# Attention products of two x tiles at a time, and count rounds spread evenly, in a two-layer graph kernel

**Trace summary.** One profiled execution on the slowest core, in us unless ns is written; L12 is line 12 of the kernel. 1 busy time (PEld: TensorE's weight loads), 2 busy tenths in 40 slices (PEclk: granted clock), 3 DMA queues, 4 the chain that ended last, 5 costly groups with the idle time before them and its releaser, 6 DMA issues.

```text
span 2498.3 us, 42702 instructions
## 1 busy us (share of the span) xinstructions
PE 2428.6 (97%) x10313; PEld 1685.4 (67%) x10313; DVE 1350.6 (54%) x2633; ACT 1058.1 (42%) x2985; POOL 1604.2 (64%) x1671
## 2 busy tenths in 40 slices
PE   6999999999989999999989999999998999999998
PEld 2755666666589999999976566666554555555554
DVE  8438666655588888888884323333331332332232
ACT  1111000000189999999974110000002566666664
POOL 1277777767377777777735776666713777777774
PEclk9999999999999999999989999999998999999999
DMA  8642334333189999989843212322225999999996
GB/s 301 188 134 55 95 97 108 96 81 83 55 299 325 318 314 318 316 307 327 296 145 99 87 56 75 94 82 81 69 68 168 340 336 344 337 340 344 337 337 235
DMA packets 164480, 505.16 MB, mean 202 GB/s; under 512 B 55800, under 2 KB 61473, under 8 KB 164132
## 3 DMA queue, kind: packets, MB, share of 16 engines
q0 software_dynamic: 95664, 354.41, 42.2%
q1 hardware_dynamic: 54449, 143.18, 17.8%
q10 hardware_dynamic: 14256, 6.14, 1.1%
HBM read 424.00 MB, written 79.54 MB: 202 GB/s over the span
## 4 chain that ended last, share of the span: by engine, by line
PE 91%; DMA 3%; POOL 2%; DVE 2%; issue 1%; DVEq 0%; ACT 0%; ACTq 0%; SPq 0%; POOLq 0%
PE banks L962 32%; PE banks L1000 23%; PE banks L1024 11%; PE banks L1020 11%; PE banks L847 7%; PE banks L678 3%; PE banks L868 1%; POOL q_fill L1397 1%; PE banks L863 1%; DMA big<-q_fill 1%; PE banks L671 1%; POOL big L1410 1%; PE banks L689 1%; DVE big L1606 1%; DVE ring L1478 1%
## 5 line engine op out<-in xcount | busy, mean ns | idle before, releaser
L1435 POOL DMA_INDIRECT ring<-xr_table,row_idx x704 | 667.0, 947 | 307.9 <-PE banks L1000 99.1
L1410 POOL DMA_INDIRECT big<-k_table,row_idx x700 | 683.4, 976 | 275.2 <-issue 203.3
L1214 ACT ACTIVATE work<-work,wE 128x125 f32<-128x125 f32 x1760 | 553.5, 388 | 37.2 <-DVE work L1874 22.6
L962 PE MATMUL banks<-work 128*125 128x384 f32 x1440 | 497.2, 488 | 0.0
L1000 PE MATMUL banks<-ring,work 128*125 128x193 f32 x2816 | 471.9, 327 | 7.6 <-ACT work L1214 7.6
L1000 PEld LDWEIGHTS banks<-ring,work 128*125 128x125 f32 x2816 | 465.5, 188 | 7.8 <-issue 7.8
L1891 DVE TENSOR_TENSOR big<-big,banks 125x772 f32 x440 | 421.6, 958 | 65.3 <-PE banks L1000 56.4
L1756 DVE TENSOR_TENSOR ring<-ring,banks 125x384 f32<-125x384 f32 x300 | 165.7, 553 | 448.0 <-PE banks L962 446.9
L962 PEld LDWEIGHTS banks<-work 128*125 128x125 f32 x1440 | 263.4, 188 | 167.7 <-issue 0.2
L962 PE MATMUL banks<-big,work 128*125 128x384 f32 x1080 | 373.3, 488 | 0.0
L1236 ACT ACTIVATE work<-rel,wE 128x125 f32<-128x125 f32 x440 | 216.2, 491 | 234.8 <-PE banks L1024 225.7
(11 more groups left out here) (266 smaller groups left out, 1951.2 us busy)
## 6 DMA issues: line engine op xcount, KB each, us to landing
xr_table<-ring SPq DMA_DIRECT2D x75, 337.8 KB
xr_table<-ring SPq DMA_DIRECT2D x75, 336.9 KB
work<-in_L_gnn_W SPq DMA_DIRECT2D x36, 384.0 KB, 6.4
ring<-xr_table,row_idx POOLq DMA_INDIRECT x704, 5.1
big<-k_table,row_idx POOLq DMA_INDIRECT x700, 2.4
work<-in_x_turned SPq DMA_DIRECT2D x25, 375.0 KB, 5.2
out<-work SPq DMA_DIRECT2D x25, 336.0 KB
work<-in_x SPq DMA_DIRECT2D x23, 336.0 KB
```

What stands on the lines that cost most here:

```text
L962: last = pe.matmul(bank[b][0:TN, 0:HALF], left_side(left, pair)[:, c, :], right_side(l, left, r)[:, c, :], start=(left in ("A11", "S1", "S ...
L1214: last = nc.scalar.activation(one_hots[l][:, slot, h, :], hot[:, slot, :], ACT.Copy, scale=wE[:, bass.ds(st, 1), h:h + 1].rearrange("p a b ...
L1410: nc.gpsimd.indirect_dma_start(k_at(l, st), None, ktab[l], bass.IndirectOffsetOnAxis(ap=row_idx[:, st:st + 1], axis=0)).then_inc(s["k_gath ...
L1435: nc.gpsimd.indirect_dma_start(row_slot(l, st % GS), None, xrtab[l], bass.IndirectOffsetOnAxis(ap=row_idx[:, st:st + 1], axis=0)).then_inc ...
```

**Starting point.**

- time, median of 3: 2502.09 us (2500.42 to 2502.72)
- profiled execution's own time: 2499.97 us
- its span: 2498.3 us
- PE busy: 2428.6 us (97%)
- DVE busy: 1350.6 us (54%)
- POOL busy: 1604.2 us (64%)
- ACT busy: 1058.1 us (42%)
- granted TensorE clock, mean: 0.987

**Computes.**

```python
def rgat_conv(x, W, q, k, b, src, dst, etype, heads, out_ch, n_nodes):
    xr = jnp.einsum('nd,rdf->rnf', x, W)          # 3 relations
    oi = xr[etype, dst]
    oj = xr[etype, src]
    alpha = jax.nn.leaky_relu(oi @ q + oj @ k, 0.2)
    m = jax.ops.segment_max(alpha, dst, num_segments=n_nodes)
    e = jnp.exp(alpha - m[dst])
    z = jax.ops.segment_sum(e, dst, num_segments=n_nodes)
    a = e / (z[dst] + 1e-16)
    msg = (a[:, :, None] * oj.reshape(-1, heads, out_ch)).reshape(-1, heads * out_ch)
    return jax.ops.segment_sum(msg, dst, num_segments=n_nodes) + b

h = jax.nn.elu(rgat_conv(x, W1, q1, k1, b1, src, dst, etype, 4, 192, n))
x = layernorm(x + rgat_conv(h, W2, q2, k2, b2, src, dst, etype, 1, 768, n))
```

**Modification.** The tiles of x are taken in 13 groups, two tiles each but for one of a single tile, with one matmul of 250 columns per chunk where there were two of 125; one copy takes the results of a group. Ten count rounds instead of thirteen lie between the 18 chunks of W1, evenly, and seven instead of four with the groups of x, one ahead of each. The store of the counts stands ahead of the copies of group 6, where it stood behind those of tile 8, the load ahead of the copies of the next group, and the transposes and sums of the counts behind groups 9 and 10. Semaphore counts of layer two follow.

```diff
--- before.py
+++ after.py
@@ -124,7 +124,11 @@
     PASS_SPOTS = [[196, 198, 200, 202], [190]]
     E_SPOTS = [[205, 207], [194]]
 
-    COUNTS_AT = 8
+    GROUPED = [(t, t + 1) for t in range(0, NT - U, 2)] + [(NT - U, NT - U + 1), (NT - U + 2,), (NT - U + 3, NT - U + 4)]
+    FLATS = len(GROUPED)
+    COUNTED_WITH_W = 10
+    COUNTS_AT = HROUNDS - COUNTED_WITH_W - 1
+    assert [t for group in GROUPED for t in group] == list(range(NT)) and COUNTS_AT + 6 < FLATS
     EDGES_AT = 4
 
     def units_before(l, n):
@@ -388,6 +392,22 @@
             flat = xT[:, k, :] if k < 3 else xring[:, k, :]
             return flat[:, 0:DC * rows].rearrange("p (c n) -> p c n", c=DC)
 
+        def x_group(tiles):
+
+            first = tiles[0]
+            if first < NT - U:
+                room = first % ROOMS
+                at = room * D if (room + 2) * D <= RL * R * HM else AMAX_AT - (ROOMS - room) * D
+                rows = big[:, at:at + 2 * D]
+            else:
+                at = WORK[0] + (first - (NT - U)) * D + (WORK[1] if first - (NT - U) >= 3 else 0)
+                rows = work[:, at:at + len(tiles) * D]
+            return rows.rearrange("p (i x) -> p i x", x=D)[:, :, 0:DC * TN].rearrange("p i (c n) -> p i c n", c=DC)
+
+        def first_flat_qk(k, n):
+
+            return ring[0:2 * R * HEADS[0], 6, k % 2 * 2 * P:k % 2 * 2 * P + n * TN]
+
         def flat_qk(l, k):
 
             return ring[0:2 * R * HEADS[l], 6, k % 2 * P:k % 2 * P + TN]
@@ -529,7 +549,7 @@
             for c in range(DC):
                 load_w1(0, c)
             for t in range(ROOMS):
-                sp.wait_ge(LS[0]["qk_done"], 2 + WT + t + 1)
+                sp.wait_ge(LS[0]["qk_done"], 2 + WT + t // 2 + 1)
                 load_room(ROOMS + t)
                 load_w1(1 + t // DC, t % DC)
             for c in range(ROOMS - DC, DC):
@@ -699,36 +719,44 @@
                                             ident[0:2 * H, 0:2 * H])
                     last.then_inc(w_turned, 1)
 
-                def first_products(t):
-
-                    if t < NT - U:
-                        pe.wait_ge(room_loaded[t % ROOMS // 2], 32 * (t // ROOMS + 1))
-                        chunks = x_room(t % ROOMS).rearrange("p (c n) -> p c n", c=DC)
-                    else:
-                        pe.wait_ge(s["row_loaded"][t - (NT - U)], 16)
-                        chunks = xT_slot(t - (NT - U), TN)
-                    pe.wait_ge(s["flat_copied"], t + 1)
-                    products(5 + t % 2, chunks)
-
-                def first_turn(t):
-
-                    if t >= 2:
-                        pe.wait_ge(s["qk_copied"], 2 + WT + t - 1)
-                    pe.wait_ge(s["flat_copied"], t + 3)
+                def first_products(u):
+
+                    tiles = GROUPED[u]
+                    for t in tiles:
+                        if t >= NT - U:
+                            pe.wait_ge(s["row_loaded"][t - (NT - U)], 16)
+                    if tiles[0] < NT - U:
+                        pe.wait_ge(room_loaded[tiles[0] % ROOMS // 2], 32 * (tiles[0] // ROOMS + 1))
+                    pe.wait_ge(s["flat_copied"], u + 1)
+                    chunks = x_group(tiles)
+                    out_ = bank[5 + u % 2][0:2 * R * H, 0:len(tiles) * TN].rearrange("q (i n) -> q i n", n=TN)
+                    for c in range(DC):
+                        last = pe.matmul(out_, wsb[:, c, NQK - 2 * R * H:NQK], chunks[:, :, c, :],
+                                         start=(c == 0), stop=(c == DC - 1))
+                    last.then_inc(s["qk_done"], 1)
+
+                def first_turn(u):
+
+                    n = len(GROUPED[u])
+                    if u >= 2:
+                        pe.wait_ge(s["qk_copied"], 2 + WT + GROUPED[u - 1][0])
+                    pe.wait_ge(s["flat_copied"], u + 3)
                     pe.sem_inc(turn_gate, 1)
-                    pe.transpose(bank[3 + t % 2][0:TN, 0:2 * R * H], flat_qk(0, t % 2), ident[0:2 * R * H, 0:2 * R * H]
-                                 ).then_inc(s["flat_turned"], 1)
+                    for i in range(n):
+                        last = pe.transpose(bank[3 + u % 2][0:TN, i * 2 * R * H:(i + 1) * 2 * R * H],
+                                            first_flat_qk(u, n)[:, i * TN:(i + 1) * TN], ident[0:2 * R * H, 0:2 * R * H])
+                    last.then_inc(s["flat_turned"], 1)
 
                     pe.wait_ge(s["xT_ready"], t + 3)
-                    pe.wait_ge(s["flat_copied"], l * NT + t + 2)
+                    pe.wait_ge(s["flat_copied"], l * FLATS + t + 2)
                     pe.wait_ge(s["qk_copied"], t + 1)
                     products(6, xT_slot(k, TN))
 
                 def flat_turn(t, k):
 
-                    pe.wait_ge(s["flat_copied"], l * NT + t + 3)
+                    pe.wait_ge(s["flat_copied"], l * FLATS + t + 3)
                     pe.sem_inc(turn_gate, 1)
                     pe.transpose(bank[6][0:TN, 256:256 + 2 * R * H], flat_qk(l, k), ident[0:2 * R * H, 0:2 * R * H]
                                  ).then_inc(s["flat_turned"], 1)
@@ -777,7 +805,7 @@
                     done = 0
                     for n in range(WT):
                         w_products(n)
-                        if done < 3 * (n + 1) // 4:
+                        if done < COUNTED_WITH_W * (n + 1) // WT:
                             hist(done)
                             done += 1
                         if n % DC == 1 and n > DC:
@@ -785,24 +813,20 @@
                     w_turns(R - 1)
                     pe.wait_ge(s["qk_copied"], 2 + WT)
 
-                    def flats(a, b):
-                        for t in range(a, b):
-                            first_products(t)
-                            if t > 0:
-                                first_turn(t - 1)
-
-                    rest = HROUNDS - done
-                    for n in range(rest):
-                        hist(done + n)
-                        if n == rest - 1:
-                            hist_end()
-                        flats(2 * n, 2 * n + 2)
-                    flats(2 * rest, COUNTS_AT + 5)
-                    turn_counts()
-                    flats(COUNTS_AT + 5, COUNTS_AT + 6)
-                    sum_counts()
-                    flats(COUNTS_AT + 6, NT)
-                    first_turn(NT - 1)
+                    for u in range(FLATS):
+                        if done < HROUNDS:
+                            hist(done)
+                            done += 1
+                            if done == HROUNDS:
+                                hist_end()
+                        first_products(u)
+                        if u > 0:
+                            first_turn(u - 1)
+                        if u == COUNTS_AT + 3:
+                            turn_counts()
+                        if u == COUNTS_AT + 4:
+                            sum_counts()
+                    first_turn(FLATS - 1)
                 else:
                     pe.sem_inc(s["xT_turned"], U)
                     x_turn(0, 0)
...
@@ -1089,14 +1113,17 @@
                         act.dma_start(ktab[l].rearrange("(t p r) h -> p t (r h)", p=TN, r=R)[a:b, bass.ds(U * i, U), :],
                                       qk_node[a:b, bass.ds(U * i, U), R * H:2 * R * H]).then_inc(s["k_stored"], 16)
 
-                def first_flat(t):
-                    act.wait_ge(s["flat_turned"], t)
-                    gate(s["qk_done"], WT + t + 3)
-                    nc.scalar.copy(flat_qk(0, t % 2), bank[5 + t % 2][0:2 * R * H, 0:TN]).then_inc(s["flat_copied"], 1)
-
-                def first_nodes(t):
-                    gate(s["flat_turned"], t + 2)
-                    nc.scalar.copy(qk_node[0:TN, t, 0:2 * R * H], bank[3 + t % 2][0:TN, 0:2 * R * H]).then_inc(s["qk_copied"], 1)
+                def first_flat(u):
+                    n = len(GROUPED[u])
+                    act.wait_ge(s["flat_turned"], u)
+                    gate(s["qk_done"], WT + u + 3)
+                    nc.scalar.copy(first_flat_qk(u, n), bank[5 + u % 2][0:2 * R * H, 0:n * TN]).then_inc(s["flat_copied"], 1)
+
+                def first_nodes(u):
+                    n = len(GROUPED[u])
+                    gate(s["flat_turned"], u + 2)
+                    nc.scalar.copy(qk_node[0:TN, GROUPED[u][0]:GROUPED[u][0] + n, 0:2 * R * H].rearrange("p i a -> p (i a)"),
+                                   bank[3 + u % 2][0:TN, 0:n * 2 * R * H]).then_inc(s["qk_copied"], n)
 
                 def x_turns(i, last_turn=False, first=False):
                     for k in range(U):
@@ -1123,19 +1150,22 @@
                         nc.scalar.copy(qk_cols(0)[:, :, :, r, :],
                                        bank[r][:, 0:DC * 2 * H].rearrange("p (c a h) -> p c a h", c=DC, a=2)
                                        ).then_inc(s["qk_copied"], DC)
-                    for t in range(NT):
-                        first_flat(t)
-                        if t > 0:
```

(22 more changed lines are left out.)

**Predicted.** The prediction took VectorE's path through `start_at` and the q scan to the meeting in the dense stream as the bound: 2502 - 2 (`start_at` sooner) + 4 (half clock) = 2504 us; predicted 2503.5 us, range 2497 to 2509.

**Effect.** New time over old: 1.0021, so close to no change.

The changed kernel takes 2507.59 us (median of 31 runs, 2505.64 to 2509.57) beside 2502.44 us for the kernel before (31 runs, 2499.96 to 2505.38). The ratio is 1.0021, 95% interval [1.0015, 1.0026]: slower by 5.2 us.

What follows compares the result with a forecast made beforehand.

Steps and rivals of the forecast that it cites:

- What sets the end: Meeting in the dense stream: TensorE's transpose needs VectorE's q scan, which hangs on `start_at`; only an earlier `start_at` helps.
- the start of the dense products: TensorE's first dense product, claimed near 102 us, 17 us sooner, without setting the end.
- the forecast wait of some 15 us: TensorE's idle time at the transpose in the dense stream that needs the ends of VectorE's q scan.
- the term that was mis-sized: Count rounds on VectorE: their slower start was to cost up to 3 us ahead of `start_at`.
- The second term: Way of the counts to `start_at`: earlier store and load were to give 3 to 5 us back.
- The x products 10 us earlier: Stage of W1 chunks: with ten count rounds instead of thirteen, the products of x begin about 10 us earlier.
- The forecast of 3 us from pairing itself: Products of x on TensorE: two tiles at a time save some tenths of a microsecond a pair, perhaps 3 us.
- The clock: Dense records behind TensorE's wait at the meeting: half clock over some 8 us costs about 4 us on the path.
- The sum of the forecast: Whole kernel: 2 us won by `start_at`, 4 us lost to the clock, 2502 - 2 + 4 = 2504 us.
- the case for a faster kernel: Rounds end no later, `start_at` moves 5 us or more, clock free: about 2496 us; faster by over 0.2% had 0.17.

**Why the prediction was right about the path and wrong about the sizes.**

**What sets the end, right.** The prediction said that the start of the dense products (it forecast 17 us sooner) does not count, because the dense stream contains a transpose that waits for the end of VectorE's q scan, and that only an earlier `start_at` could bring this forward. The changed kernel began its dense products 8.6 us sooner (110.83 against 119.47 us), waited 14.71 us at that transpose and left it 6.19 us later than the kernel before (189.79 against 183.60 us), which is the delay of `start_at` (110.99 against 104.80 us). With twenty matmuls of no use, 13 us of work, put into the wait, nothing moved later. That the forecast wait of some 15 us was met is luck: it was to come from 17 us and 2 us, both sooner, and came from 8.6 us sooner and 6.2 us later.

**The main cause of the slowdown, and the term that was mis-sized.** The prediction took `start_at`, the write of each node's first row on which VectorE's scan hangs, 2 us sooner, from at most 3 us lost on the rounds and 3 to 5 us won on the counts' way through DRAM. The second term was right: counts to `start_at` took 20.8 instead of 24.9 us, 4.1 us won, by a store that is issued 0.4 instead of 4.9 us behind the counts. The first was mis-sized: the counts were done 10.25 us later (90.17 against 79.92 us). So the spread of the 17 count rounds is what makes the kernel slower. With the rounds back in their old places and all the rest of the change kept, the time fell by 7.4 us, from 2507.59 to 2500.15 us, and the counts were done at 82.03 us. Put alone on the kernel before, with the counts' steps moved behind the last round, the spread cost 4.6 us (2506.96 us). The two figures differ because the parts do not simply add: in that kernel the counts needed 18.9 us to become `start_at`, 6 us less than in the kernel before.

**Why the rounds end 10 us later.** VectorE can build each of the three parts of a round only when TensorE has used that part of the round before. In the old order TensorE takes three rounds to every four W1 chunks, in the new one ten to eighteen. The trace shows three losses. The second round now stands behind the fourth chunk instead of the third, and TensorE starts that chunk at 21.5 us after waiting 5.97 us for its load, so that VectorE waits 7.67 us; it builds its fifth round at 35.82 instead of 32.20 us, 3.6 us late. Where two chunks stand between rounds VectorE waits 1.95 and 2.73 us, and is some 7.5 us late at the ninth. The first group of x runs at half clock, 5.00 instead of 2.71 us, and VectorE waits another 2.76 us behind it: 10.5 us late from there to the last round (86.02 against 75.51 us). The third loss does not belong to the spread alone: with the rounds back and the counts stored two groups later, the first group ran at half clock too (5.20 us) and VectorE waited 2.98 us, and the counts were done at 81.85 us. Some 8 of the 10.25 us went away with the rounds. The prediction counted VectorE's work, 17 times 3.42 us, and up to 3 us for the slower start; it did not ask when VectorE may start each later round. In all VectorE waited 18.3 us for TensorE where it had waited 8.0 us, and that is the whole delay of the counts.

**The x products 10 us earlier, wrong.** The prediction had the products of x begin some 10 us sooner, because a W1 stage with fewer rounds would be shorter. With three rounds fewer between the chunks, they began only 2.6 us sooner (65.37 against 67.96 us), since VectorE was later with the third to the tenth round, and waits for W1 chunks appeared between them (0.51, 1.34 and 0.25 us). The three rounds moved over cost their time there again. The forecast of 3 us from pairing itself was right: a group of two and its turn take 2.96 us (90.06 to 93.02 us) where two tiles took twice 1.62 us, some 0.28 us less for each of twelve pairs.

**The clock, right in kind, too large here.** The forecast was 4 us of half clock (1.2 instead of 2.4 GHz) behind the long wait; the 12 dense records behind it took 5.72 us, and the step from the meeting to the copied carry 5.66 us against 4.03 us: 1.6 us. The kernels with the rounds back paid 2.8 us (after a wait of 6.33 us) and, with the counts stored later, 2.6 us (after 12.58 us), so the cost did not grow with the wait. Filling the wait with matmuls brought it back to 4.04 us. The Trainium skill, in "TensorE: Matmul & The Clock Gate", section "Why this matters for your kernels", advises against idle gaps between bursts of matmuls because the array falls back to its slow clock; the trace agrees: the granted clock between 180 and 210 us was 0.78 in the changed kernel, and 1.00 both with the wait filled and in the kernel before, whose wait there is 0.47 us.

**The sum.** By the profile the change costs 6.2 us at the meeting and 1.6 us of clock, 7.8 us at the first half product of a pair (249.93 against 242.11 us); the medians differ by 5.2 us, because the profiled execution of before lay 2.5 us below its median. Two errors met: the rounds were underrated by 7 us or more, and the clock overrated by 2.4 us. The sum of the forecast was a loss of 2 us. That the time fell into the forecast range owes something to this, and to the range being wide enough for it. The most likely outcome was to be within 0.2% (0.62); the measured ratio of 1.0021 lies just beyond that, with an interval on both sides of the border, where the forecast gave 0.21. Of the case for a faster kernel, near 2496 us (rounds no later, `start_at` 5 us sooner, no cost of the clock), nothing came true, and even with the rounds back `start_at` came only 0.6 us sooner and the clock cost 2.8 us.

**What pairing was worth.** With the rounds in their old places, pairing and the sooner counts together brought 2.2 us (2500.15 us, ratio 0.9989 [0.9980, 0.9998]); with the counts stored 5.6 us later than that, and 3 us later than in the kernel before, the time was 2505.78 us. So the earlier store is worth the 5.6 us between these two, and the saved TensorE time turns into a wait. Where the 2.2 us come from is open: the profile of that kernel is 2.2 us behind that of the kernel before at the first half product (244.32 against 242.11 us), and two profiles differ by as much from one execution to the next. Whether pairing with the store at exactly its old time would cost or gain wasn't tried.

**What to carry to other kernels.**

Where two engines hand small rounds to each other through a single buffer, spreading the rounds evenly over the consumer's other work can hold the producer back: place them by when the producer may start the next, most of all early, where the consumer waits for loads. Before shortening the work of the busiest engine, look for waits for other engines inside its later stream; at the one here TensorE already waited 0.47 us, so all of its 8.6 us of earliness became idle time, with a slower clock behind it. Then follow what that meeting waits for back to its first step, and shorten that.

**What the runs showed of the hardware.**

A store of 56 x 56 numbers to DRAM took 5.46 us from its issue to the issue of the load that waits for it, while the DMA engines were full (382 GB/s and a full share between 85 and 91 us in the kernel before), and 3.23 us at 97 us, when they had run dry (12 GB/s between 97 and 103 us in the kernel with the spread alone). The Trainium skill, in "DMA: Bandwidth & Descriptors", section "Anatomy of one DMA — SWDGE (gpsimd) path", puts the fixed part of a DMA that GpSimd issues at about 2.0 us. The stores here are issued by ScalarE; both lie above that figure. In the other kernels, with stores issued between 82 and 91 us, it took 5.3 to 7.1 us. That the load on the DMA engines makes the difference fits these figures; no run changed the load alone.

The cost of the half clock behind a wait varied from 1.6 to 2.8 us among four kernels (changed, rounds back, rounds back with the counts later, spread alone) with the same work behind waits of 6.33 to 14.71 us, and the shortest wait had the highest. What decides it was not found.

The half clock also came without a long wait ahead of it. In the changed kernel the granted clock fell to 0.50 at about 63.3 us, while TensorE ran the parts of a count round with waits of 0.4 to 0.7 us between them, and was back at 1.00 at 70.0 us. The kernel before has the same kind of waits between 65 and 68 us and stays at 1.00.

Executions of one first stage differ: the counts were done at 90.17 us in the changed kernel and at 88.55 us in the one with added matmuls, which differ only behind 172 us. A single profile is good to about 2 us here.
